# GpSimd instead of ScalarE for the normalised copy of h in the norm stage, with the stage's loop written out

## The edit

GpSimd no longer makes -mean x factor. It reads h from `hres`, adds the negative mean and multiplies by the factor, both one value per partition, and writes `xs`; ScalarE's activation that did this from factor and shift is gone. GpSimd takes over its waits. `tiles` writes all slots out, with no hardware loop.

```diff
-        def tiles(eng, slot, head, lag):
+        def tiles(slot, lag):
 
-            turns = (NT - head) // TB
-            for s in range(head):
-                slot(s, s, 0)
-            with eng.Fori(0, turns) as i:
-                for r in range(head, head + TB):
-                    slot(i * TB + r, r, i)
-            for s in range(head + turns * TB, NT + lag):
+            for s in range(NT + lag):
                 slot(s, s, 0)
...
@@ GpSimd, norm_slot
+                    n = i * TB + (r - 2)
+                    if r >= 4:
+                        pool.wait_ge(xsT_ps, s * 2 - 6)
                     pool.wait_ge(rstd2_made, s - 1)
-                    pool.tensor_tensor(nmr2[:, t:t + 1], nmean2[:, t:t + 1], rs2[:, t:t + 1], ALU.mult)\
-                        .then_inc(shift2_made, 1)
+                    pool.wait_ge(h_made, s - 1)
+                    stand(pool)
+                    pool.tensor_scalar(xs[:, r % 2, :], hres[:, n, :], nmean2[:, t:t + 1], rs2[:, t:t + 1], ALU.add, ALU.mult).then_inc(xs_made, 1)
...
-            tiles(pool, norm_slot, 5, 4)
+            tiles(norm_slot, 4)
...
@@ ScalarE, norm_slot
-                if tile_live(r, 2):
-
-                    t, n = (r - 2) % TB, i * TB + (r - 2)
-                    if r >= 4:
-                        act.wait_ge(xsT_ps, s * 2 - 6)
-                    act.wait_ge(shift2_made, s - 1)
-                    act.wait_ge(h_made, s - 1)
-                    stand(act)
-                    act.activation(xs[:, r % 2, :], hres[:, n, :], ACT.Identity, scale=rs2[:, t:t + 1],
-                                   bias=nmr2[:, t:t + 1]).then_inc(xs_made, 1)
```

More of the change, by code:

```diff
@@ L698, in norm_slot @@
                                    bank(2 + 2 * ((r - 1) % 2), 2), ACT.Copy).then_inc(h_made, 1)
-                if tile_live(r, 2):
-                    t, n = (r - 2) % TB, i * TB + (r - 2)
-                    if r >= 4:
-                        act.wait_ge(xsT_ps, s * 2 - 6)
-                    act.wait_ge(shift2_made, s - 1)
-                    act.wait_ge(h_made, s - 1)
-                    stand(act)
-                    act.activation(xs[:, r % 2, :], hres[:, n, :], ACT.Identity, scale=rs2[:, t:t + 1],
-                                   bias=nmr2[:, t:t + 1]).then_inc(xs_made, 1)
-            tiles(act, norm_slot, 5, 4)
+            tiles(norm_slot, 4)
             schedule(act, slot)
@@ L978, in _ @@
             dve.wait_ge(o_made, NG)
-            tiles(dve, norm_slot, 5, 4)
+            tiles(norm_slot, 4)
             dve.wait_ge(hkeep_out, 16 * NT)
@@ L1234, in _ @@
             pe.wait_ge(Bsb_in, 48)
-            tiles(pe, norm_slot, 5, 4)
+            tiles(norm_slot, 4)
             pe.wait_ge(xlo_made, NT * 2)
```

## The computation

```python
h = _L0_tok_ref(x, A, B)                      # low-rank token embedding, 2048 x 1024
h = h + _L0_attn_ref(_layernorm(h), Wqk_w, Wqk_b, Wv_w, Wv_b, Wo_w, Wo_b)
h = h + _L0_ffn_ref(_layernorm(h), gate_q, gate_s, up_q, up_s, down_q, down_s)

def _layernorm(x, axis=-1, eps=1e-05):
    m = jnp.mean(x, axis=axis, keepdims=True)
    v = jnp.var(x, axis=axis, keepdims=True)
    return (x - m) / jnp.sqrt(v + eps)
```

## Where the time went without the edit

| what | before |
|---|---|
| median of 3 runs | 1483.31 us (1483.04 to 1485.75) |
| the profiled execution's own time | 1482.25 us |
| its span | 1480.4 us |
| PE busy over the span | 1391.1 us (94%) |
| ACT busy | 1097.8 us (74%) |
| DVE busy | 970.3 us (66%) |
| POOL busy | 372.3 us (25%) |
| norm stage, 229 to 261 us: PE, DVE, ACT, POOL busy in 32 us | 28.23, 23.39, 26.19, 5.84 us |
| ACT per tile there: copy of `oT`, two high parts, copy of h, normalised copy | 0.28, 1.08, 1.03, 1.25 us |
| POOL per tile there: power, product | 0.54, 0.19 us |
| start of two successive tiles' transposes in the loop | 248.00 and 252.04 us |
| last normalised copy | 277.20 to 278.45 us |
| last transposes, first matmul of the feed-forward block | 278.49 and 281.88 us |

### Its profile

One profiled execution on the slowest core, in us unless ns is written; L12 is line 12 of the kernel. 1 busy time (PEld: TensorE's weight loads), 2 busy tenths in 40 slices (PEclk: granted clock), 3 DMA queues, 4 the chain that ended last, 5 costly groups with the idle time before them and its releaser, 6 DMA issues.

```text
span 1480.4 us, 20788 instructions
## 1 busy us (share of the span) xinstructions
PE 1391.1 (94%) x6571; PEld 628.5 (42%) x6571; DVE 970.3 (66%) x1429; ACT 1097.8 (74%) x1193; POOL 372.3 (25%) x493
## 2 busy tenths in 40 slices
PE   5568988799999999999999999999999999999997
PEld 2213334334444444444444444444444444444445
DVE  4648747347666676666666676666766667666666
ACT  1447858787787777877787777877778777877773
POOL 5311111122122221222212222222212222122218
PEclk7569999899999999999999999999999999999998
DMA  3770003310111101111011111111011110111226
GB/s 81 165 120 1 1 29 128 128 43 17 42 43 43 43 28 43 43 43 30 27 43 43 43 31 40 43 43 40 16 43 43 43 43 28 43 43 61 96 114 228
DMA packets 36018, 82.09 MB, mean 55 GB/s; under 512 B 6114, under 2 KB 16771, under 8 KB 35984
## 3 DMA queue, kind: packets, MB, share of 16 engines
q1 hardware_dynamic: 35376, 81.49, 17.7%
q0 software_dynamic: 512, 0.13, 0.1%
q10 hardware_dynamic: 96, 0.04, 0.0%
HBM read 61.37 MB, written 19.92 MB: 55 GB/s over the span
## 4 chain that ended last, share of the span: by engine, by line
PE 85%; ACT 5%; POOL 3%; DVE 2%; issue 2%; DMA 2%; SPq 0%; ACTq 0%; POOLq 0%; DVEq 0%
PE banks L1284 26%; PE banks L1285 26%; PE banks L1271 25%; PE banks L1164 2%; PE banks L1145 2%; ACT sums L707 1%; PE banks L1134 1%; PE banks L1227 1%; POOL wreg L578 1%; ACT hres L697 1%; ACT xT L652 1%; DMA qkd<-hres 1%; POOL xT L578 1%; ACT hres L649 1%; PE banks L1053 1%
## 5 line engine op out<-in xcount | busy, mean ns | idle before, releaser
L996 DVE SCALAR_TENSOR_TENSOR hres<-banks,cur,hres 128x512 f32<-128x512 f32 x864 | 630.6, 748 | 320.7 <-PE banks L1271 319.8
L1284 PE MATMUL banks<-xT,wreg 128*128 128x512 f16 x1792 | 681.0, 380 | 3.5 <-DVE xT L950 1.4
L1285 PE MATMUL banks<-xT,wreg 128*128 128x512 f16 x1792 | 680.7, 380 | 0.0
L667 ACT ACTIVATE banks<-banks,cur 128x1024 f32<-128x1024 f32 x392 | 426.5, 1088 | 159.9 <-PE banks L1285 159.3
L1271 PE MATMUL banks<-zT,wreg 128*128 128x512 f16 x1792 | 533.8, 380 | 0.0
L670 ACT ACTIVATE banks<-banks,cur 128x1024 f32<-128x1024 f32 x392 | 426.6, 1088 | 80.1 <-PE banks L1285 79.7
L1284 PEld LDWEIGHTS banks<-xT,wreg 128*128 128x128 f16 x1792 | 175.3, 98 | 228.6 <-DVE sums L1012 10.0
L1271 PEld LDWEIGHTS banks<-zT,wreg 128*128 128x128 f16 x1792 | 175.6, 98 | 206.4
L1285 PEld LDWEIGHTS banks<-xT,wreg 128*128 128x128 f16 x1792 | 175.7, 98 | 205.7 <-issue 1.6
L526 POOL CAST zT<-sums 128x512 f16<-128x512 f32 x112 | 68.6, 613 | 723.0 <-DVE sums L1012 723.0
L528 POOL TENSOR_TENSOR zT<-sums,zT 128x512 f16<-128x512 f32 x112 | 129.7, 1158 | 9.0
(11 more groups left out here) (147 smaller groups left out, 609.2 us busy)
## 6 DMA issues: line engine op xcount, KB each, us to landing
qst<-gu_q SPq DMA_DIRECT2D x56, 512.0 KB, 3.2
qst<-dn_q SPq DMA_DIRECT2D x28, 512.0 KB, 4.6
hkeep<-hres SPq DMA_DIRECT2D x16, 512.0 KB, 2.6
xT<-qkd SPq DMA_DIRECT2D x36, 128.0 KB, 6.0
xT<-hkeep SPq DMA_DIRECT2D x8, 512.0 KB, 6.6
out<-xT SPq DMA_DIRECT2D x16, 256.0 KB, 3.1
qkd<-hres SPq DMA_DIRECT2D x8, 384.0 KB, 3.0
wreg<-hkeep SPq DMA_DIRECT2D x5, 512.0 KB, 7.0
```

What stands on the lines that cost most here:

```text
L667: act.activation(bank(0, 2), bank(0, 2), ACT.Copy, scale=cur[:, a, k:k + 1])\
L996: dve.scalar_tensor_tensor(out=av, in0=ps, scalar=sc, in1=av, op0=ALU.mult, op1=ALU.add)\
L1284: pe.matmul(bank(2 * m + h), w, xT[:, 2 * p + h, k, 0, :], start=(k == 0), stop=False, skip_group_check=k > 0)
L1285: pe.matmul(bank(2 * m + h), w, xT[:, 2 * p + h, k, 1, :], start=False, stop=True, skip_group_check=k > 0)\
```

## On the chip

Faster: a run takes 1.2% less time than it did.

The changed kernel takes 1466.32 us (median of 6 runs, 1463.22 to 1468.75), against 1483.96 us for the kernel before (6 runs, 1483.04 to 1485.75). The ratio is 0.9878 with a 95% interval of 0.9863 to 0.9894, that is 16 to 20 us less. The profiled execution took 1466.49 us; its span is 1464.7 us, against 1480.4 us.

What follows compares the result with a forecast made beforehand. The prediction took ScalarE to bound the norm stage, with TensorE next. Slots 7 us, head 0.8 us and end 1 to 2 us, less 1 us contention, made about 8 us less: 1475 us, range 1471 to 1480.5.

Steps and rivals of the forecast that it cites:

- ScalarE sets the pace; the change takes 1.25 us per tile off it.: Norm stage, about 209 to 282 us: ScalarE was said to bound it, keeping about 2.4 us per tile after the change.
- The four pieces that the forecast listed: Norm stage's chain of waits per tile: copy of h 1.03, normalised copy 1.13, TensorE's first four transposes 0.67, first eviction 0.46 us.
- TensorE is next, with a slot of 3.3 to 3.4 us: Norm stage after the change: TensorE, nearly without a gap from 223.80 to 226.89 us, would be the next limit.
- thirteen slots shrink, eight by 0.6 and five by 0.4 us, together 7 us: Norm stage: steps of 4.04 us inside the loop and 3.87 us where written out would shorten, together 7 us.
- The second ring of the forecast: Norm stage: ScalarE's eviction, VectorE's low part and the o copy back to TensorE, said to be as long as TensorE's slot.
- Head and end: "0.8 us, and another 1 to 2 us": Norm stage: first transposes no longer wait behind ScalarE, 0.8 us; ScalarE's last copy starts earlier, another 1 to 2 us.
- Contention may take back 1 us: Norm stage: GpSimd and VectorE working side by side might slow each other, a loss of 1 us.
- GpSimd's pass, bounded by 1.0 to 2.4 us: Norm stage: GpSimd's new pass over 128x1024 float32, bounded from its nearest operations; with the power at most 3 us.
- the way to the other side: Norm stage: GpSimd's pass takes over 3.5 us, its slot becomes 4.3 us, the time 1487 us; chance of slower 0.05.
- The hardware loop: Norm stage: the step between tiles' transposes was read as 4.04 us inside the loop, 3.87 us where written out.

## Review

### Why the prediction was wrong

The forecast was 1475 us, 8 us less, with a range of 1471 to 1480.5; 1466.32 us was measured, 17.6 us less. Direction and place were right, the size was half.

**The main cause of the gain.** Before, a ring of waits ran through two engines, as the timeline of the kernel before shows (start us, us, engine, line, operation, idle before):

```profile
222.50 1.25 ACT L707 ACTIVATE sums<-hres,nmr,rs 128x1024 f32<-128x1024 f32 x1
...
223.80 1.09 PE L1227 MATMUL banks<-identf,sums 128*128 128x128 f32 x8 [0.51 <-ACT sums L707]
224.50 1.08 ACT L690 ACTIVATE xT<-banks 128x512 f16<-128x512 f32 x2 [0.58 <-PE banks L1227]
...
225.47 1.03 ACT L697 ACTIVATE hres<-banks 128x1024 f32<-128x1024 f32 x1
...
226.37 1.25 ACT L707 ACTIVATE sums<-hres,nmr,rs 128x1024 f32<-128x1024 f32 x1
```

ScalarE makes the normalised copy of a tile; TensorE's transposes of it start 1.30 us after the copy's start, ScalarE's eviction of them 0.70 later, ScalarE's copy of h of a later tile 0.97 later, the next normalised copy 0.90 later: 3.87 us, with ScalarE waiting 0.58 to 0.76 us in it for the transposes. (The chain of waits, which starts an operation's piece only where the one before it ends, has 1.17 and 1.03 for the first and the last; the sum is the same.) Which engine makes the copy, and how much ScalarE does, mattered little. With GpSimd making the copy and ScalarE repeating the same pass unused, the kernel took 1466.97 us; with one further wait, of the transposes for that unused pass, it took 1479.83 us, at 3.89 us a step. With the copy left on ScalarE, the loop written out and only the copy of h put behind it, it took 1468.24 us, which is 14.0 us under the kernel before on the same chip. The change won because it took the copy out of the ring.

**"ScalarE sets the pace; the change takes 1.25 us per tile off it."** Right as to where the waits end, wrong as to why. The four pieces that the forecast listed (copy of h, normalised copy, TensorE's first four transposes, first eviction: 1.03, 1.13, 0.67 and 0.46 us, with 0.58 us of small pieces between them) are the ring itself; it was read as ScalarE's load. ScalarE's durations in a slot (0.28, 1.08, 1.03 and 1.25 us) add up to 3.64 us, close to the step of 3.87, and looked like a full engine. When ScalarE had the same work and nothing waited for it, the slot took it 3.19 us from start to start, since consecutive activations overlap. The Trainium skill, "Perfetto Trace Analysis", section Optimizing Scalar/DVE Operations, says that the data-access overhead counts for about twice as much in an instruction's profiled latency as the engine is busy with it, because the half that acknowledges the write overlaps the next instruction. This trace agrees that there is such an overlap: the successor of a copy of h of 1.08 us started 0.91 us after it.

**"TensorE is next, with a slot of 3.3 to 3.4 us", and "thirteen slots shrink, eight by 0.6 and five by 0.4 us, together 7 us".** This is the step that failed, the term of the sum that was mis-sized: the thirteen steps gave back 10.47 us (51.74 to 41.27), 0.81 each. It failed twice. The sum didn't use its own bound: 4.04 and 3.87 less 3.35 are 0.69 and 0.52, or 8.1 us. And the bound itself was too high. It is the 3.09 us from the transposes at 223.80 to the transpose of `o` at 226.89, plus that transpose's whole 0.27 us. But these transposes had waited, and the projection began 0.93 us after them, not the 0.87 of an unbroken stream; and in such a stream the next eight start 0.11 to 0.17 us after the start of the transpose of `o`, not 0.27. In the changed kernel this makes 3.14 and 3.23 us in turn.

The second ring of the forecast (eviction, low part, VectorE's copy of `o`, back to TensorE), called as long as TensorE's slot, came close to it: in the changed kernel VectorE's copy of `o` ended at 224.23, and the transpose that reads it began at 224.35, with no wait of TensorE's matmuls shown there. With the copy put ahead of the evictions this ring took in some 1.1 us of ScalarE and became the limit, at 4.24 us a step.

**Head and end: "0.8 us, and another 1 to 2 us".** Nearly right. The head gave 0.96 us, the end 1.75 + 0.72 = 2.47 us. Of the latter 0.9 us is TensorE's clock, which I had not counted: the last eight transposes took 1.97 us at a granted clock of 0.50 before and 1.09 us at full clock after. It is in part luck, since a kernel with the same waits ahead of them took 1.77 us.

**"Contention may take back 1 us".** No such cost shows: VectorE's statistics took 690 ns before and after, its low part 668 and then 658 ns. So the 1 us that was taken off the sum for it was not there. Together: of the 5.9 us between the forecast's 8 and the stage's 13.9, 3.5 are the thirteen steps (10.47 against 7), 1.0 this, and the rest the head and the end.

**GpSimd's pass, bounded by 1.0 to 2.4 us; over 3.5 us, with a slot of 4.3, as the way to the other side.** (3.5 and the power's 0.54 us make 4.04, not 4.3.) It took 1.20 us and, in the middle of the stage, ended 1.5 us ahead of the transposes that read it; only the last eight transposes waited for it, 1.49 us. The Trainium skill, "GPSIMD Engine Reference", section Engine selection, says that against VectorE operations with two inputs are about twice as slow on GpSimd and those with one run at roughly line rate. The trace agrees roughly: a two-input subtraction of 128x512 took 1158 ns on GpSimd (2.26 ns per element and partition) and 658 ns on VectorE, which reads one input from PSUM, and the one-input pass took GpSimd 1.17 ns per element and partition; no pass of that kind ran on VectorE. The forecast's upper bound of 2.4 us was that subtraction's rate.

**The hardware loop**, for which the forecast had 0.17 us in each of eight slots: right in size for the slots. Written out alone it gave 2.9 us by the medians (ratio 0.9976, 0.9965 to 0.9988) and 1.1 us in the trace from tile 0's transposes on. With the move made and the loop kept on three engines the kernel took 1469.86 us, at 3.40 us a step where the changed kernel has 3.14 and 3.23; so the move alone is worth 12.1 us, and writing out the loop 2.9 to 3.5 us.

**What stays open.** The stage accounts for 13.9 us. The profiled executions differ by 15.8 us and the medians by 17.6. The 0.9 us ahead of the stage are within what executions differ by there: the stage began between 208.5 and 210.8 us in the eight kernels that were profiled. The 0.9 us behind it lie at the very end: from the end of GpSimd's last product the span went on for 5.1 to 5.3 us in the two kernels with a loop, and for 4.1 to 4.2 us in the six with the loop written out; what fills this 1 us the trace does not show. The last 1.9 us lie with the kernel before, whose profiled execution, at 1482.25 us, was faster than each of its six runs in the comparison (1483.04 to 1485.75), while that of the changed kernel was at its median. On the two chips of the experiments the kernel before took 1481.97 and 1482.26 us; the changed kernel was not run there, and the one with ScalarE's unused pass was 15.0 us under it.

### What to carry to other kernels

Before moving work off an engine that looks full, follow one step of the chain of waits round to where it began. If the engine appears in it more than once with a wait for another engine between, the step may be a ring, and its price, as here, the ring's length and not the engine's work; the cheapest cure can be to change the order in its queue so that what others wait for comes ahead of what nobody waits for soon (10.9 us here for two exchanged operations), and every other ring has to be counted too, as the order that made the step 4.24 us shows. The floor under such a change is the next engine's slot taken from start to start in a stretch without waits.

### What the runs showed that was not expected

- ScalarE can be busy in 26.00 of 26 us beside a TensorE that is busy in 26.00 of 26 us, at no cost that these runs show: the kernel with the unused pass is, at 1466.97 us, within the changed kernel's own spread. The Trainium skill, "Perfetto Trace Analysis", section Identifying the Most-Contended Engine, takes the share of busy time as the way to find the engine to optimize first, and for ScalarE also as a fair measure of how close it is to its limit. Here the share did not tell what set the pace: between 229 and 255 us ScalarE was busy for 21.51 us in the kernel before and for all 26.00 in the one with the pass put back, and the latter is the faster by 15 us.
- One wait on a semaphore, with no work added, cost 12.9 us (1466.97 to 1479.83) over 16 tiles, or 12.6 with each taken against the kernel before on its own chip.
- Eight transposes of 128x128 in float32 took TensorE 1.09 us from start to end behind a wait, and held up what followed by 0.87 us in an unbroken stream.
